# Inverse row products and transforms issued in pairs, behind every second tile of a product's upper half, with the second parity over two other PSUM banks

## The chip, the cores and the metric

The kernel runs on the 8 cores of one Trainium2 chip (trn2). Every core does its own images with the same program. The metric is the device time of the slowest core, in microseconds. The engines of a core are TensorE (PE; its weight loads are PEld), VectorE (DVE), ScalarE (ACT), GpSimd (POOL) and SyncE (SP), which issues the transfers. Each has its own queue of instructions, worked in order, and they wait for each other by semaphores.

## The reference

Sixteen images of 32 x 32 pixels with 384 channels go through two residual blocks. The first is what matters here:

```
x1 = x + conv(group_norm(x))
conv(x):
  h  = scale * relu(x @ w_pw1)**2 + bias          # 384 -> 768 channels
  f  = rfft2(h)                                    # over the 32 x 32 pixels
  f  = softshrink(relu(f @ w1 + b1) @ w2 + b2)     # complex, 8 blocks of 96 channels
  return (irfft2(f) + h) @ w_pw2                   # 768 -> 384 channels
```

The second block is a small convolution over a gated sum of four experts, for which the mean of x1 decides. Every core works through 6 images: 4 whose means it needs for the gates, and 2 of its own, whose result it writes.

## The kernel before, in words

A loop over the 6 images (`iteration(b)` on each engine, L828 for PE, L1004 for ACT, L1344 for DVE, L1535 for POOL) holds everything; the end of an image's inverse transform lies in the next image's iteration. The order of the work is written out by hand, engine by engine. An iteration goes through these stages:

- **First product.** `pw1(b, n)` (L572) makes 16 tiles of 128 pixels by 384 hidden channels, n = 0 to 7 for the lower half of the hidden channels and n = 8 to 15 for the upper half. Each is 9 matmuls (three terms of a split product, L586 to L588). Two banks of PSUM alternate, so a tile waits for the rectifier of the tile before the last. ACT rectifies (`relu`, L915, the instruction at L918), POOL squares (`square`, L1497, at L1502), and DVE turns two tiles into their sum and difference (`fold_rows`, L1067, at L1073 and L1075).
- **Transform.** `transform(b, tile, parity)` (L591, at L597) multiplies 128 channels of the folded hidden rows with a table of the two-dimensional transform; there are 6 channel tiles (0 to 2 of the lower half of the hidden channels, 3 to 5 of the upper) and two parities of the frequency. It needs all folded rows of its half. It fills two banks, `col_bank`, banks 4 and 5. ACT copies one bank (`fold_copy`, L930, at L935), DVE adds and subtracts the other (`fold`, L1077, at L1083 and L1085), and then the even parity is finished on DVE (`fold_even`, L1087, its instructions at L465 to L469 and L1096) and the odd one on POOL (`fold_odd`, L1504, the same lines). Tiles 0 to 2 come in the upper half of the first product, one parity behind each of the tiles n = 8 to 13 (`groups_beside`, L387); tiles 3 to 5 come in the next stage.
- **Inverse of the image before.** While b > 0, `inverse_rows(b - 1, n)` (L754, at L765), six pieces of 128 channels by 512 pixels, stand behind the same tiles n = 8 to 13, right behind the transform. Each fills one of four banks (`tail_bank`, banks 2, 3, 6 and 7). DVE adds a piece to x (`residual`, L1139, at L1145) and later takes its statistics (`bn_x1`, L1158, at L1150). Piece 0 waits for transfers through DRAM that regroup the rows.
- **Layers 1 and 2** (`layer1_x`, L602; `layer1_y`; `layer2_x`; `layer2_y`), in 8 units u, with the transforms of tiles 3 to 5 between them (`group_of`, L375), the first of them behind layer 1 of unit 0. Layer 1 alternates over banks 6 and 7.
- **Second product** and the way to the spectrum by columns (`columns`), whose result goes through DRAM.

On DVE, in the upper half, each turn n does the fold of its parity, `fold_even` if the parity is the even one, the residual of piece n - 8, and, when n is odd and under 15, `fold_rows` of tiles n - 1 and n. Behind turn 14 come the statistics of piece 0, behind turn 15 those of piece 1, the last `fold_rows`, the four other statistics and the fold of tile 3. On POOL the squares go in order, with `fold_odd` of tile 0 ahead of square 11, of tile 1 ahead of square 13 and of tile 2 behind square 15.

Of the kernel before, what the change touches and what calls it, by code (L numbers as in the profile page):

```python
# [8 lines left out]
ALU = mybir.AluOpType  # L9
# [4 lines left out]
P = 128  # L14
# [3 lines left out]
NT = TOK // P  # L18
RT = P // W
KC = C // P  # L20
# [156 lines left out]
def build(nc, x, w_pw1, star, mlp1_in, mlp2_in, w_pw2, c1w, c1b, clw, clb, c2, gate_w, gate_b, tables, stencils, out, at):  # L177
    with ExitStack() as ctx:
# [8 lines left out]
        front_bank, l2_bank, col_bank, l1_bank, small_bank = bank[0:2], bank[0:4] + bank[5:6], bank[4:6], bank[6:8], bank[4]  # L187
# [199 lines left out]
        def groups_beside(n):  # L387

            return [divmod(n - NT, 2)] if 0 <= n - NT < 2 * HT else []
# [175 lines left out]
        def _(pe):  # L565
# [25 lines left out]
            def transform(b, tile, parity):  # L591
# [3 lines left out]
                ge(pe, fold_sb, 4 * HT * b + 2 * tile + parity)  # L595
                for t in range(RT):
                    i = mm(col_bank[t // 2][:, t % 2 * 2 * NFOLD:(t % 2 + 1) * 2 * NFOLD],  # L597
# [4 lines left out]
            def layer1_x(b, u, i):  # L602
# [8 lines left out]
                if c >= 2:  # L611
                    pe.wait_ge(mid_sb, 3 * UNITS * b + c - 1)
                elif b > 0:
                    pe.wait_ge(x1_ready, 2 * KC * b)
# [139 lines left out]
            def inverse_rows(b, n):  # L754
# [7 lines left out]
                if n >= 4:  # L762
                    pe.wait_ge(x1_ready, 2 * KC * b + n - 3)
                for j in range(4):
                    i = mm(tail_of("pixels", n)[:, j * P:(j + 1) * P], regrouped[4 * half + j][:, k * P:(k + 1) * P],  # L765
# [62 lines left out]
            def iteration(b):  # L828
# [10 lines left out]
                for n in range(NT, 2 * NT):  # L839
# [3 lines left out]
                    for group in groups_beside(n):  # L843
                        transform(b, *group)
                    if tail and n - NT < 2 * KC:
                        inverse_rows(b - 1, n - NT)
# [65 lines left out]
        def _(act):  # L912
# [17 lines left out]
            def fold_copy(b, tile, parity):  # L930
# [4 lines left out]
                fn(folds[g % (2 * HT)][:, 2:4, :], col_bank[1][:, 0:2 * 2 * NFOLD].rearrange("p (a n) -> p a n", a=2),  # L935
# [68 lines left out]
            def iteration(b):  # L1004
# [6 lines left out]
                for n in range(NT, 2 * NT):  # L1011
                    relu(b, n)
                    for group in groups_beside(n):
                        fold_copy(b, *group)
# [49 lines left out]
        def _(dve):  # L1064
# [12 lines left out]
            def fold(b, tile, parity):  # L1077

                g = 2 * tile + parity
                first = col_bank[0][:, 0:2 * 2 * NFOLD].rearrange("p (a n) -> p a n", a=2)  # L1080
# [58 lines left out]
            def residual(b, n):  # L1139
# [5 lines left out]
                v.tensor_tensor(at_, tail_of("pixels", n)[:, :], at_, ALU.add).then_inc(x1_ready, 1)  # L1145
# [198 lines left out]
            def iteration(b):  # L1344
# [6 lines left out]
                for n in range(NT, 2 * NT):  # L1351
                    for tile, parity in groups_beside(n):
                        fold(b, tile, parity)
                        if parity == 0:
                            fold_even(b, tile)
                    if tail and n - NT < 2 * KC:
                        residual(b - 1, n - NT)
                    if n % 2 == 1 and n < 2 * NT - 1:
                        fold_rows(b, n)
                    if tail and n == 2 * NT - 2:  # L1360
                        bn_x1(b - 1, 0)
# [264 lines left out]
```

## Time and profile before

| what | value |
|---|---|
| median of 3 runs | 856.49 us (854.17 to 857.48) |
| the profiled execution | 857.5 us |
| its span, on the slowest core, core 5 | 855.3 us |
| spans of the 8 cores | 845.5 to 855.3 us |
| PE busy on core 5 | 779.6 us |
| DVE busy on core 5 | 583.2 us |
| POOL busy on core 5 | 389.5 us |
| ACT busy on core 5 | 308.6 us |

The span runs from a core's first to its last instruction. Times in the rows are microseconds from the span's start, on core 5 where no core is named. Of image b = 0 the upper half of the first product lies at 40.63 to 61.85, of image b = 1 at 177.06 to 201.84. A matmul with float32 operands stands as two instructions in the trace, so a transform of one parity is x8, and so is one piece of the inverse product. A busy time of PE counts pipelined matmuls whose ends are modelled; start to start is the better measure of it.

### The profile page before, as it was taken

The numbers are of one execution on the slowest core, as the hardware profiler recorded it, in microseconds if no ns is written. First come the engines' busy times: TensorE is split into PE (matmuls) and PEld (weight loads), VectorE is DVE, ScalarE is ACT, GpSimd is POOL, SyncE is SP. The second block draws the span as 40 slices with busy tenths as digits, with TensorE's granted clock in tenths as the row PEclk, the third lists the DMA queues.
The fourth block names the chain that finished last, engine by engine and source line by source line (L and its number), as shares of the span: only waits on it lengthen the run. The fifth ranks groups of instructions, "written<-read, shape, count | busy, mean of one in ns | idle before, by whom it ended". The sixth has DMA issues, their size and how long they took to land.

```text
span 855.3 us, 13299 instructions; the slowest of 8 cores (845.5 to 855.3 us)
## 1 busy us (share of the span) xinstructions
PE 779.6 (91%) x4834; PEld 662.3 (77%) x4834; DVE 583.2 (68%) x1419; ACT 308.6 (36%) x629; POOL 389.5 (46%) x554
## 2 busy tenths in 40 slices
PE   0899989999999999999999999999996999987986
PEld 0787659998769997779897779997776997765963
DVE  5676875457887367969277877388877377873474
ACT  2345441324452325443325443334431425442112
POOL 3347556146555246563346463455461346563000
PEclk9998998999999999999999999999997999988988
DMA  8402100410300601200602102402100700300003
GB/s 239 93 12 83 34 2 20 174 54 15 97 18 21 221 8 35 84 21 12 220 14 87 35 21 78 145 14 94 28 21 1 221 14 14 105 15 10 8 1 147
DMA packets 31668, 54.15 MB, mean 63 GB/s; under 512 B 9812, under 2 KB 21268, under 8 KB 31476
## 3 DMA queue, kind: packets, MB, share of 16 engines
q1 hardware_dynamic: 31604, 53.31, 21.1%
q8 instruction: 39, 0.64, 0.3%
q14 instruction: 25, 0.20, 0.1%
HBM read 32.25 MB, written 11.01 MB: 51 GB/s over the span
## 4 chain that ended last, share of the span: by engine, by line
PE 73%; DVE 15%; POOL 5%; ACT 3%; issue 2%; DMA 1%; SPq 0%; DVEq 0%; ACTq 0%; POOLq 0%
PE bank L597 7%; PE bank L681 6%; PE bank L617 6%; PE bank L682 6%; PE bank L683 6%; PE bank L586 5%; PE bank L588 5%; PE bank L587 5%; PE bank L627 4%; PE bank L660 4%; PE bank L765 3%; PE bank L725 3%; PE bank L647 3%; DVE stat L1150 2%; POOL mix_lo L1524 2%
## 5 line engine op out<-in xcount | busy, mean ns | idle before, releaser
L1502 POOL TENSOR_TENSOR hid<-hid 128x384 f32<-128x384 f32 x96 | 86.8, 904 | 194.5 <-ACT hid L918 194.5
L1517 POOL TENSOR_TENSOR mid_lo<-mid,mid_hi 128x288 fp32r<-128x288 f32 (+1 forms) x144 | 113.5, 793 | 130.7 <-ACT mid_hi L950 128.1
L681 PE MATMUL bank<-w_pw_hi,mix_hi 128*128 128x384 f32 x288 | 104.3, 362 | 19.0 <-POOL mix_lo L1524 10.5
L586 PE MATMUL bank<-w_pw_hi,xn_hi 128*128 128x384 f32 x288 | 102.9, 357 | 9.3 <-DVE xn_lo L1197 9.3
L1524 POOL TENSOR_TENSOR mix_lo<-mix_soft,mix_hi 128x512 fp32r<-128x512 f32 x72 | 90.0, 1289 | 42.0 <-ACT mix_hi L961 42.0
L682 PE MATMUL bank<-w_pw_lo,mix_hi 128*128 128x384 f32 x288 | 100.3, 348 | 0.0
L683 PE MATMUL bank<-w_pw_hi,mix_lo 128*128 128x384 f32 x288 | 100.3, 348 | 0.0
L617 PE MATMUL bank<-spec,w 96*128 96x288 f32 (+1 forms) x384 | 100.1, 404 | 0.0
L587 PE MATMUL bank<-w_pw_lo,xn_hi 128*128 128x384 f32 x288 | 97.6, 339 | 0.0
L588 PE MATMUL bank<-w_pw_hi,xn_lo 128*128 128x384 f32 x288 | 97.5, 339 | 0.0
L597 PE MATMUL bank<-tab,hid 128*128 128x136 f32 x576 | 83.6, 289 | 15.0 <-DVE hid L1075 8.1
L597 PEld LDWEIGHTS bank<-tab,hid 128*128 128x128 f32 x576 | 75.1, 193 | 28.3 <-issue 15.9
L918 ACT ACTIVATE hid<-bank 128x384 f32<-128x384 f32 x96 | 47.0, 491 | 132.8 <-PE bank L588 132.8
L1073 DVE TENSOR_TENSOR hid<-hid 128x384 f32<-128x384 f32 x48 | 28.1, 586 | 93.4 <-POOL hid L1502 93.4
L617 PEld LDWEIGHTS bank<-spec,w 96*128 96x128 f32 x384 | 70.6, 193 | 16.0 <-issue 4.2
L681 PEld LDWEIGHTS bank<-w_pw_hi,mix_hi 128*128 128x128 f32 x288 | 56.9, 197 | 25.8 <-issue 8.7
L948 ACT ACTIVATE mid<-bank,bias1x 128x288 f32<-128x288 f32 (+1 forms) x96 | 46.8, 487 | 81.9 <-PE bank L617 81.9
L1112 DVE SCALAR_TENSOR_TENSOR mix_soft<-bank,below_at,mix_soft 96x288 f32<-96x288 f32 (+1 forms) x144 | 71.6, 497 | 5.1
L1108 DVE SCALAR_TENSOR_TENSOR mix_soft<-bank,bias,spec 96x288 f32<-96x288 f32 (+1 forms) x144 | 70.4, 489 | 3.5 <-PE bank L660 3.4
L950 ACT ACTIVATE mid_hi<-mid 128x288 fp32r<-128x288 f32 (+1 forms) x144 | 62.0, 431 | 4.6
L586 PEld LDWEIGHTS bank<-w_pw_hi,xn_hi 128*128 128x128 f32 x288 | 55.0, 191 | 11.0 <-DVE xn_lo L1197 10.3
L647 PE MATMUL bank<-mid_hi,w2x_hi 128*96 128x288 f32 (+1 forms) x192 | 59.8, 311 | 3.5 <-POOL mid_lo L1517 2.5
(185 smaller groups left out, 1579.3 us busy)
## 6 DMA issues: line engine op xcount, KB each, us to landing
xin<-in_x SPq DMA_DIRECT2D x33, 512.0 KB, 5.5
by_row<-mix SPq DMA_DIRECT2D x40, 192.0 KB, 2.7
spec<-by_row SPq DMA_DIRECT2D x40, 192.0 KB, 3.8
spec<-spec SPq DMA_DIRECT2D x36, 136.0 KB, 2.3
mix_soft<-spec SPq DMA_DIRECT2D x36, 72.0 KB, 2.0
mix_soft<-spec SPq DMA_DIRECT2D x36, 64.0 KB, 2.0
x_last<-in_x SPq DMA_DIRECT2D x3, 512.0 KB, 6.6
out<-xin SPq DMA_DIRECT2D x6, 256.0 KB, 2.3
```

The costliest lines, as they stand in the source:

```text
L586: mm(o, hi, w_pw1_hi[:, k, cols], start=(k == 0), stop=False)
L587: mm(o, hi, w_pw1_lo[:, k, cols], start=False, stop=False)
L588: i = mm(o, xn_lo[:, k, t], w_pw1_hi[:, k, cols], start=False, stop=(k == KC - 1))
L597: i = mm(col_bank[t // 2][:, t % 2 * 2 * NFOLD:(t % 2 + 1) * 2 * NFOLD], hid_m[m][:, 2 * t + 1 - parity, j * P:(j + 1) * P], fold_table_sb ...
L617: t = mm(o, w1_of[r][:, kb, 0:P], spec[:, slot(kb), r, lo:hi], start=(r == 0), stop=(r == 1))
L647: mm(o, w2x_hi[:, kb, cols], upper, start=True, stop=False)
L681: mm(o, hi, w_pw2_hi[:, k, :], start=(k == 0), stop=False)
L682: mm(o, hi, w_pw2_lo[:, k, :], start=False, stop=False)
L683: t = mm(o, lo, w_pw2_hi[:, k, :], start=False, stop=(k == 2 * HT - 1))
L1502: g.tensor_tensor(r, r, r, ALU.mult).then_inc(square_sb, 1)
L1517: g.tensor_tensor(mid_lo[at_], mid[at_], mid_hi[u // 4][at_], ALU.subtract).then_inc(mid_lo_sb, 1)
L1524: g.tensor_tensor(kept_of(mix_lo[tile], half), kept_of(mix_soft[tile], half), kept_of(mix_hi[:, tile], half), ALU.subtract).then_inc(mix_s ...
```

## The change

- The transforms and the inverse products stand behind every second tile only, n = 9, 11 and 13 (`pair_beside`). Behind such a tile come, on PE, both inverse products of a pair (pieces 2i and 2i + 1) and then both parities of transform tile i. They stood singly behind n = 8 to 13, the transform first.
- For tiles 0 to 2 the second parity goes over banks 6 and 7 (`columns_bank`), so a transform there waits for the fold of the same parity of the tile before, and no longer for the fold right before it.
- The inverse products have banks 2 and 3 only (`pixel_bank`), except for the last image, so a piece waits for the residual of the piece before the last.
- On ACT both copies stand behind the rectifier of the odd tile.
- On DVE a pair's order is: both folds, `fold_even`, both residuals, `fold_rows`. The statistics of pieces 0 and 1 both stand behind turn 14; nothing stands between them in either kernel.
- Layer 1 of unit 0 waits for the sixth fold, where it waited for the last residual.
- On POOL the order stays as it was.

```diff
@@ -184,7 +184,7 @@
         bank = [ctx.enter_context(nc.psum_tensor(f"bank{i}", [P, 512], F32)) for i in range(8)]
-        front_bank, l2_bank, col_bank, l1_bank, small_bank = bank[0:2], bank[0:4] + bank[5:6], bank[4:6], bank[6:8], bank[4]
+        front_bank, l2_bank, l1_bank, small_bank = bank[0:2], bank[0:4] + bank[5:6], bank[6:8], bank[4]
         pw2_bank = {4: bank[6], 5: bank[7], 6: bank[0], 7: bank[1], 0: bank[3], 1: bank[2], 2: bank[5], 3: bank[5]}
@@ -384,9 +384,16 @@
         def freed_by(n):
             return max((m for m in range(n) if l2_at(m) == l2_at(n)), default=-1)
-        def groups_beside(n):
-            return [divmod(n - NT, 2)] if 0 <= n - NT < 2 * HT else []
+        def pair_beside(n):
+            return [(n - NT) // 2] if n % 2 and 0 <= (n - NT) // 2 < HT else []
+        def columns_bank(tile, parity):
+            return bank[6:8] if tile < HT and parity else bank[4:6]
+        def pixel_bank(b, n):
+            return bank[2 + n % 2] if b < NI - 1 else tail_of("pixels", n)
         def spec_places(b, tile, parity):
@@ -592,9 +599,9 @@
                 m, j = divmod(tile, HT)
                 pe.wait_ge(hid_ready, NT * b + RT * (m + 1))
-                ge(pe, fold_sb, 4 * HT * b + 2 * tile + parity)
+                ge(pe, fold_sb, 4 * HT * b + 2 * tile + parity - (tile < HT))
                 for t in range(RT):
-                    i = mm(col_bank[t // 2][:, t % 2 * 2 * NFOLD:(t % 2 + 1) * 2 * NFOLD],
+                    i = mm(columns_bank(tile, parity)[t // 2][:, t % 2 * 2 * NFOLD:(t % 2 + 1) * 2 * NFOLD],
                            hid_m[m][:, 2 * t + 1 - parity, j * P:(j + 1) * P],
@@ -610,8 +617,8 @@
                 if c >= 2:
                     pe.wait_ge(mid_sb, 3 * UNITS * b + c - 1)
-                elif b > 0:
-                    pe.wait_ge(x1_ready, 2 * KC * b)
+                else:
+                    pe.wait_ge(fold_sb, 4 * HT * b + 2 * HT)
                 o = l1_bank[c % 2][:, 0:hi - lo]
@@ -759,10 +766,11 @@
                     pe.wait_ge(back_sb[0], NT // 2)
                     pe.wait_ge(back_sb[1], NT // 2)
-                if n >= 4:
-                    pe.wait_ge(x1_ready, 2 * KC * b + n - 3)
+                banks = 2 if b < NI - 1 else 4
+                if n >= banks:
+                    pe.wait_ge(x1_ready, 2 * KC * b + n + 1 - banks)
                 for j in range(4):
-                    i = mm(tail_of("pixels", n)[:, j * P:(j + 1) * P], regrouped[4 * half + j][:, k * P:(k + 1) * P],
+                    i = mm(pixel_bank(b, n)[:, j * P:(j + 1) * P], regrouped[4 * half + j][:, k * P:(k + 1) * P],
                            table("row_inv"), start=True, stop=True)
@@ -840,10 +848,11 @@
                     if (b, n) == (0, NT):
                         pe.wait_ge(setup_dve, 4)
-                    for group in groups_beside(n):
-                        transform(b, *group)
-                    if tail and n - NT < 2 * KC:
-                        inverse_rows(b - 1, n - NT)
+                    for i in pair_beside(n):
+                        for half in range(2) if tail else ():
+                            inverse_rows(b - 1, 2 * i + half)
+                        for parity in range(2):
+                            transform(b, i, parity)
                 if not tail:
@@ -932,7 +941,7 @@
                 ge(act, spec_sb[parity], 2 * HT * b + tile + 1 - HT)
                 act.wait_ge(spec_ps, 4 * HT * b + g + 1)
-                fn(folds[g % (2 * HT)][:, 2:4, :], col_bank[1][:, 0:2 * 2 * NFOLD].rearrange("p (a n) -> p a n", a=2),
+                fn(folds[g % (2 * HT)][:, 2:4, :], columns_bank(tile, parity)[1][:, 0:2 * 2 * NFOLD].rearrange("p (a n) -> p a n", a=2),
                    ACT.Copy).then_inc(copy_sb, 1)
@@ -1010,8 +1019,9 @@
                 for n in range(NT, 2 * NT):
                     relu(b, n)
-                    for group in groups_beside(n):
-                        fold_copy(b, *group)
+                    for i in pair_beside(n):
+                        for parity in range(2):
+                            fold_copy(b, i, parity)
                     if not tail and n == NT + 5:
@@ -1077,7 +1087,7 @@
             def fold(b, tile, parity):
                 g = 2 * tile + parity
-                first = col_bank[0][:, 0:2 * 2 * NFOLD].rearrange("p (a n) -> p a n", a=2)
+                first = columns_bank(tile, parity)[0][:, 0:2 * 2 * NFOLD].rearrange("p (a n) -> p a n", a=2)
                 to, done = folds[g % (2 * HT)], 4 * HT * b + g + 1
@@ -1142,7 +1152,7 @@
                     dve.wait_ge(x_again, 16 * KC * (b + 1))
                 at_ = x_of(b)[:, k, by_half(half)]
-                v.tensor_tensor(at_, tail_of("pixels", n)[:, :], at_, ALU.add).then_inc(x1_ready, 1)
+                v.tensor_tensor(at_, pixel_bank(b, n)[:, :], at_, ALU.add).then_inc(x1_ready, 1)
             def bn(src, n, ready, count, done):
@@ -1349,16 +1359,16 @@
                 fold_rows(b, NT - 1)
                 for n in range(NT, 2 * NT):
-                    for tile, parity in groups_beside(n):
-                        fold(b, tile, parity)
-                        if parity == 0:
-                            fold_even(b, tile)
-                    if tail and n - NT < 2 * KC:
-                        residual(b - 1, n - NT)
+                    for i in pair_beside(n):
+                        for parity in range(2):
+                            fold(b, i, parity)
+                        fold_even(b, i)
+                        for half in range(2) if tail else ():
+                            residual(b - 1, 2 * i + half)
                     if n % 2 == 1 and n < 2 * NT - 1:
                         fold_rows(b, n)
-                    if tail and n == 2 * NT - 2:
-                        bn_x1(b - 1, 0)
+                    for i in range(2) if tail and n == 2 * NT - 2 else ():
+                        bn_x1(b - 1, i)
                 for u in range(UNITS + 1):
@@ -1380,7 +1390,6 @@
                     if tail:
                         if u == 0:
-                            bn_x1(b - 1, 1)
                             fold_rows(b, 2 * NT - 1)
@@ -1537,9 +1546,9 @@
                     square(b, n)
                 for n in range(NT, 2 * NT):
-                    for tile, parity in groups_beside(n - 2):
-                        if parity and n < 2 * NT - 1:
-                            fold_odd(b, tile)
+                    for i in pair_beside(n - 2):
+                        if i < HT - 1:
+                            fold_odd(b, i)
                     square(b, n)
```

## Rows read from the trace of the kernel before

**Rows 1.** The chain that ended last, share of the span by engine.

```profile
PE 73%; DVE 15%; POOL 5%; ACT 3%; issue 2%; DMA 1%; SPq 0%; DVEq 0%; ACTq 0%; POOLq 0%
```

**Rows 2.** Waits of PE: us in total, times, longest us.

```profile
PE bank L597 <- DVE hid L1075: 8.1, 7, 1.3
PE bank L597 <- DVE mix L1085: 6.8, 12, 0.7
```

**Rows 3.** Stretches: us, busy by engine, granted clock, DMA; images 0 and 1.

```profile
40.63:61.85 21.22, 19.39 (x121) 17.75 (x121) 16.25 (x41) 8.27 (x17) 11.36 (x20) 1.00 0.13 47
177.06:201.84 24.78, 23.67 (x170) 23.35 (x169) 18.60 (x49) 6.31 (x14) 11.44 (x21) 1.00 0.05 12
```

**Rows 4.** PE in order of time, image 1: start us, us, instructions [wait].

```profile
179.89 1.19 PE L597 MATMUL bank<-tab,hid 128*128 128x136 f32 x8 [1.11 <-DVE hid L1075]
...
183.38 1.09 PE L597 MATMUL bank<-tab,hid 128*128 128x136 f32 x8
184.30 1.05 PE L765 MATMUL bank<-tab,spec 128*128 128x128 f32 x8
185.11 0.42 PE L586 MATMUL bank<-w_pw_hi,xn_hi 128*128 128x384 f32 x1
...
186.76 1.09 PE L597 MATMUL bank<-tab,hid 128*128 128x136 f32 x8
...
200.28 0.34 PE L586 MATMUL bank<-w_pw_hi,xn_hi 128*128 128x384 f32 x1
...
205.08 1.19 PE L597 MATMUL bank<-tab,hid 128*128 128x136 f32 x8
...
208.72 1.05 PE L597 MATMUL bank<-tab,hid 128*128 128x136 f32 x7 [0.72 <-DVE mix L1085]
```

**Rows 5.** ACT in order of time, image 1.

```profile
183.58 0.49 ACT L918 ACTIVATE hid<-bank 128x384 f32<-128x384 f32 x1 [2.00 <-PE bank L588]
184.56 0.40 ACT L935 ACTIVATE mix<-bank 128x272 f32<-128x272 f32 x1 [0.50 <-PE bank L597]
```

**Rows 6.** DVE in order of time, image 1.

```profile
182.56 0.51 DVE L465 TENSOR_TENSOR spec<-mix 128x136 f32<-128x136 f32 x2
...
183.41 0.22 DVE L469 TENSOR_TENSOR spec<-mix 128x68 f32<-128x68 f32 x1
...
183.80 0.68 DVE L1145 TENSOR_TENSOR xin<-bank,xin 128x512 f32<-128x512 f32 x1
184.99 0.44 DVE L1083 TENSOR_TENSOR mix<-bank,mix 128x272 f32<-128x272 f32 x1 [0.52 <-ACT mix L935]
...
185.83 0.68 DVE L1145 TENSOR_TENSOR xin<-bank,xin 128x512 f32<-128x512 f32 x1
186.43 0.55 DVE L1073 TENSOR_TENSOR hid<-hid 128x384 f32<-128x384 f32 x1
...
199.94 0.55 DVE L1073 TENSOR_TENSOR hid<-hid 128x384 f32<-128x384 f32 x1
...
203.46 0.81 DVE L1073 TENSOR_TENSOR hid<-hid 128x384 f32<-128x384 f32 x1 [1.19 <-POOL hid L1502]
...
208.13 0.44 DVE L1085 TENSOR_TENSOR mix<-bank,mix 128x272 f32<-128x272 f32 x1
```

**Rows 7.** POOL in order of time, images 0 and 1.

```profile
46.89 0.86 POOL L1502 TENSOR_TENSOR hid<-hid 128x384 f32<-128x384 f32 x1 [2.80 <-ACT hid L918]
...
184.15 0.82 POOL L1502 TENSOR_TENSOR hid<-hid 128x384 f32<-128x384 f32 x1 [3.62 <-ACT hid L918]
```

**Rows 8.** DVE in order of time, image 0.

```profile
46.99 0.85 DVE L469 TENSOR_TENSOR spec<-mix 128x68 f32<-128x68 f32 x1
```

**Rows 9.** A stretch of image 0 on core 5, columns as in rows 3.

```profile
66.95:73.70 6.75, 6.27 (x20) 5.55 (x21) 4.51 (x9) 2.08 (x6) 6.75 (x9) 0.50 0.53 172
```

**Rows 10.** A stretch of image 0 on core 4.

```profile
66.90:70.30 3.40, 3.40 (x13) 3.04 (x14) 3.37 (x6) 0.40 (x1) 3.40 (x4) 0.50 0.06 15
```

**Rows 11.** A stretch of image 0 on core 0.

```profile
65.40:68.80 3.40, 2.88 (x16) 2.32 (x16) 3.37 (x7) 1.70 (x4) 3.40 (x5) 1.00 0.12 27
```

## The prediction

> **What bounds the kernel now.** I read the chain that ended last first: 73% of the span is PE and 15% is DVE [rows 1], so time is won by closing PE's waits, and lost by opening new ones. Next I read who makes PE wait. The change touches two of those lines, both of them a transform (L597): it waits 8.1 us in all for the folded hidden rows of `fold_rows` (L1075) and 6.8 us for DVE's `fold` (L1085) to empty its two banks [rows 2]. Then I read the upper half itself. In the first image it takes 21.22 us, in a later one 24.78 us, at a granted clock of 1.00 [rows 3]. PE's order of work in a later image shows one wait there, 1.11 us ahead of the first transform. After that tile, transform and inverse product follow each other without one: a period is 3.38 us (183.38 to 186.76), of which the transform has 0.92 and a tile alone is 1.56 (200.28 to 201.84) [rows 4]. So PE works at its own rate there, and pairing can win only what is waiting.
>
> **What the change can win.** First image (no inverse products): the work is 8 tiles of 1.56 and 6 transforms of 0.92, 18.0 us, against 21.22 [rows 3, 4]. The 3.2 us between them are waits for the hidden rows and, ahead of nearly every other transform, for the fold of the transform before it, since all share two banks. Afterwards the first transform stands one tile later (its rows are folded by then) and each parity has its own banks, whose fold has a whole pair, 4.96 us, to end in. Gain 3.2 us. Later images: two tiles and six periods are 3.12 + 20.28 = 23.40, against 24.78: gain at most 1.38 us each.
>
> **What it adds, in each of the five later images.** The residuals move behind both folds and `fold_even` on DVE, and the inverse products get two banks for four. So the first inverse product of a pair waits for the first residual of the pair before. Worked from the end of a pair's last transform: ACT's copy starts 0.26 later (184.30 to 184.56) and takes 0.40 [rows 5]; DVE's fold starts at 0.69 (184.99) and hands over 0.84 later (185.83); `fold_even` takes 1.24 (182.56 to 183.80); the residual 0.68; the semaphore to PE 0.15 (fold's end 208.57 to PE's 208.72) [rows 4, 6]. That is 3.60 us. PE covers it with two tiles, 1.65 behind a transform (185.11 to 186.76) and 1.56, so 3.21 us [rows 4]. The wait is 0.4 us, and some 0.1 us to refill the array, as the transform behind the 1.11 us wait took that much longer than the next one (1.19 for 1.09) [rows 4]. Twice in an image: 1.0 us. Bounds 0.8 and 1.2.
>
> The larger cost is behind the last pair. Call T the start of layer 1 (201.84 before) [rows 3]. On DVE the last pair leaves, behind the end of the last transform (T - 3.21): 0.69 + 0.84 + 1.24 + two residuals of 0.60 (185.83 to 186.43) = 3.97, so `fold_rows` of tiles 12 and 13 starts at T + 0.76, where it started at T - 1.90 (199.94). It and the two statistics behind it (`bn_x1` of pieces 0 and 1, whose DVE order doesn't change) took 2.34 us, to the idle 1.19 us that ended at 203.46. Now they end at T + 3.10, and the last `fold_rows` (tiles 14 and 15), which began at T + 1.62, begins there [rows 6]. Until tile 3's transform started behind it was 1.62 us (203.46 to 205.08), its two halves running beside GpSimd's `fold_odd`; alone a half is 0.55 for the 0.81 of the first, so 1.2 us is the least [rows 4, 6]. The transform of tile 3 starts at T + 4.3 to T + 4.7, then, where it was T + 3.24. One more collision is possible: `fold_rows` at T + 0.76 meets GpSimd's square of tile 15, which starts 0.20 + 0.49 + 0.08 = T + 0.77 [rows 5, 7]. What such a meeting costs DVE one row shows: 0.85 for an operation that takes 0.22 elsewhere, 0.63 more [rows 6, 7, 8]. Upper end T + 5.35. I take T + 4.95, between the two dearer cases, since the two starts are 0.01 us apart and `fold_odd` follows the square at once: 1.7 us later (1.05 to 2.1). All of PE's queue stands behind that transform: layer 1's second half-spectrum, layer 2, the mixing. The next transform's own wait of 0.72 us stays, since its fold stands behind the same DVE work.
>
> Sum for a later image: -1.38 + 1.0 + 1.7 = +1.3 us (bounds +0.5 and +1.9). Five of them +6.5, less 3.2 of the first image: +3.3 us (-0.7 to +6.3).
>
> **Edits at nothing.** The copies on ACT change places with nothing but a rectifier that comes 1.6 us later. GpSimd's order (squares, `fold_odd`) is as it was. Layer 1's new wait (all six folds of the upper half) is over 1.6 us ahead of T. SP issues the same transfers in the same order. In the first image ACT converts weights behind turn 13, and layer 1 needs them; both move up together, so what waits for them stays as it is. A later image's first inverse product comes 0.7 us earlier (177.06 + 3.12, against 179.89 + 0.1 + 0.92) [rows 3, 4]; it showed no wait for its loads where it stood, so a wait there is at most 0.7 us, and I take none.
>
> The profiled execution took 857.5 us (span 855.3): 857.5 + 3.3 + 5.0 = 865.8. The median of the three runs, 856.49, is 1.0 lower, so 865 on that scale.
>
> **A rule against the trace.** The operation that took 0.85 for 0.22 ran against a GpSimd square that began 0.10 us before it, and ended 0.09 after it [rows 7, 8]. The Trainium skill, SBUF — State Buffer, Who interferes with whom, says that VectorE, with two SBUF inputs, and GpSimd hold a port pair for a whole instruction and the later one is blocked; by that rule, this trace agrees. It is the mechanism of the second rival.
>
> **Rivals.**
> 1. *No drop of the clock*, and costs near their lower bounds: -0.7 to +3.3 us, 856 to 860. For it: core 0 at 1.00 after its longest wait [rows 11].
> 2. *GpSimd's square gets in ahead of `fold_even`.* The last long operation of `fold_even` (L469) starts 0.85 into it (183.41), so 0.69 + 0.84 + 0.85 = 2.38 behind the last transform; the square of the next tile starts at 1.65 + 0.77 = 2.42 [rows 4 to 7]. DVE is ahead by 0.04 us, less than these sums are good for. If the square wins, 0.63 us more falls on both residual waits and on the last `fold_rows`: +1.9 an image, +9.5 in all, 874.
> 3. *Faster: the cover holds.* It decides where the first residual of a pair lands: within 3.21 us of the last transform, with tile 3's transform at T + 3.24, PE keeps both gains, -3.2 - 5 x 1.38 = -10.1 us, 846. Against it is the 3.60 us chain, each link of it a row; for it only that sums across engines could be off by some tenths.
>
> **How the numbers follow.** Forecast (waits as summed, clock dropping in most images) 0.45; rival 1 0.25; rival 2 0.20; rival 3 0.10. A measurement of this kernel tells about 0.5% (4.3 us) from no change. The forecast and rival 2 lie over that, rival 1 within, rival 3 under: slower 0.65, same 0.25, faster 0.10. The range reaches down to 855, under the lower bound of rival 1, and up to 878: rival 2's 874 and some longer drops of the clock. It leaves out rival 3 and rival 2 with 2.7 us of clock in every image. The forecast's own range is 861 to 870.
>
> **What would show it.** Right: no wait ahead of the first transform; waits of about 0.4 us at L765 for the residual (L1145), two an image; tile 3's transform starting near T + 4.95 behind a wait of 1.5 to 2 us for L1075, and a granted clock of 0.50 behind it; the first image's upper half near 18 us. Wrong: the wait at tile 3's transform missing or under 1 us (the DVE sum is off), waits at L765 near 1.1 us (rival 2), or the loss of the later images given back before the image's end.

## The result and the profile after

The changed kernel took 863.52 us, the median of 4 runs (861.22 to 864.20), beside 855.33 for the kernel before on the same chip: ratio 1.0089 (95% interval 1.0057 to 1.012). That is 8.2 us slower, against a forecast of 8.5 to the median. The later images are alike (in all 40 the upper half takes 24.33 to 24.35 us, and tile 3's transform starts 5.06 or 5.07 us behind it), so image 1 stands for them.

The chain that ended last, after, by engine [rows 1]:

```profile
PE 69%; DVE 20%; POOL 4%; ACT 3%; issue 2%; DMA 1%; SPq 0%; DVEq 0%; ACTq 0%; POOLq 0%
```

PE gave 4 points of it to DVE, which took 5. Which wait that is, the waits of PE tell (us in total, times, longest) [rows 2]:

```profile
PE bank L604 <- DVE hid L1085: 10.5, 6, 1.8
...
PE bank L604 <- DVE mix L1095: 3.4, 7, 0.7
...
PE bank L773 <- DVE xin L1155: 2.0, 10, 0.2
```

L604 is the transform (L597 before), L1085 `fold_rows`, L1095 the fold, L773 the inverse product, L1155 the residual. The wait for the fold was halved (6.8 to 3.4), ten new ones of 0.2 came, two for each later image (0.37 us each from start to start, as told below), and the wait for hidden rows grew from 8.1 to 10.5 us though it comes one time less. Where it sits, the stretches of core 3 say (us, busy of PE, PEld, DVE, ACT, POOL, granted clock, DMA share, GB/s) [rows 3]:

```profile
39.47:57.51 18.04, 18.04 (x121) 18.04 (x121) 13.77 (x40) 8.27 (x17) 11.72 (x20) 1.00 0.04 14
...
172.54:196.88 24.34, 23.94 (x169) 23.30 (x169) 14.84 (x44) 6.32 (x14) 12.60 (x21) 1.00 0.05 12
196.88:201.95 5.07, 3.23 (x18) 1.82 (x17) 5.00 (x9) 3.32 (x7) 4.45 (x9) 1.00 0.00 0
201.95:206.38 4.43, 4.43 (x16) 3.92 (x17) 3.42 (x9) 1.18 (x3) 2.10 (x3) 0.61 0.14 31
202.30:205.70 3.40, 3.40 (x13) 3.00 (x12) 3.07 (x9) 0.53 (x2) 1.75 (x3) 0.50 0.18 41
```

The first image's upper half fell from 21.22 to 18.04. That of image 1 fell from 24.78 only to 24.34. The stretch from T (196.88) to tile 3's transform grew from 3.24 to 5.07, with DVE busy throughout, and the next one, to the transform behind it, from 3.64 (205.08 to 208.72 in [rows 4]) to 4.43, 3.40 us of it at clock 0.50. PE in order of time, image 1, core 3:

```profile
182.78 2.05 PE L773 MATMUL bank<-tab,spec 128*128 128x128 f32 x16 [0.20 <-DVE xin L1155]
184.67 2.02 PE L604 MATMUL bank<-tab,hid 128*128 128x136 f32 x16
186.44 0.43 PE L593 MATMUL bank<-w_pw_hi,xn_hi 128*128 128x384 f32 x1
...
190.02 2.05 PE L773 MATMUL bank<-tab,spec 128*128 128x128 f32 x16 [0.20 <-DVE xin L1155]
...
198.92 1.19 PE L634 MATMUL bank<-spec,w 96*64 96x288 f32 x8
201.95 1.88 PE L604 MATMUL bank<-tab,hid 128*128 128x136 f32 x8 [1.84 <-DVE hid L1085]
203.62 2.93 PE L624 MATMUL bank<-spec,w 96*128 96x256 f32 x8
206.38 1.09 PE L604 MATMUL bank<-tab,hid 128*128 128x136 f32 x8
```

The wait ahead of the first transform is gone. The 1.84 us wait stands at T + 5.07, and the eight matmuls behind it took 1.88 us where they took 1.19. The next transform has no wait left: the slow clock ate the 0.72. What tile 3's transform waited for, DVE and then POOL in order of time show [rows 6, 7]:

```profile
181.66 0.22 DVE L476 TENSOR_TENSOR spec<-mix 128x68 f32<-128x68 f32 x1
...
189.28 1.28 DVE L1155 TENSOR_TENSOR xin<-bank,xin 128x512 f32<-128x512 f32 x2
...
196.51 1.28 DVE L1155 TENSOR_TENSOR xin<-bank,xin 128x512 f32<-128x512 f32 x2
197.71 1.18 DVE L1083 TENSOR_TENSOR hid<-hid 128x384 f32<-128x384 f32 x1
198.92 0.71 DVE L1085 SCALAR_TENSOR_TENSOR hid<-hid 128x384 f32<-128x384 f32 x1
199.56 1.27 DVE L1160 BATCH_NORM_STATS2 stat<-xin 128x6 f32<-128x512 f32 x2
200.76 0.53 DVE L1083 TENSOR_TENSOR hid<-hid 128x384 f32<-128x384 f32 x1
201.33 0.57 DVE L1085 SCALAR_TENSOR_TENSOR hid<-hid 128x384 f32<-128x384 f32 x1
```

```profile
181.62 0.94 POOL L1511 TENSOR_TENSOR hid<-hid 128x384 f32<-128x384 f32 x1 [4.37 <-ACT hid L927]
...
197.65 0.82 POOL L1511 TENSOR_TENSOR hid<-hid 128x384 f32<-128x384 f32 x1 [0.62 <-ACT hid L927]
198.43 1.54 POOL L472 TENSOR_TENSOR spec<-mix 128x136 f32<-128x136 f32 x2
```

DVE runs without a gap from the last pair's folds to the last `fold_rows`: two residuals, `fold_rows` of tiles 12 and 13 from T + 0.83, two statistics (L1160), the last `fold_rows` from T + 3.88. The first `fold_rows` lies beside POOL's square of tile 15 and `fold_odd`, 1.85 us for both halves (197.71 to 199.56); the last one has POOL's short operations beside it, 0.53 and 0.57 for its halves.

Over the eight cores the transform behind tile 3's came 3.64 us after it in 10 of 40 later images and 4.27 us or more after it in 30; before it was 3.64 in all 40. The account for a mean core: -3.2 (first image) + 5 x (-0.44 + 1.83) + 30/40 x 5 x 0.8 = +6.8 us, against 6.2 measured.

### The profile page after: what moved, and what is told of

It is laid out like the page before. It is cut to its first block, busy times and chain, and to the rows that moved or that the text cites. A ratio compares the mean times of both kernels' runs of the same rounds, so it can differ in the third digit from the quotient of the medians.

```text
span 861.7 us, 13298 instructions; the slowest of 8 cores (855.9 to 861.7 us)
## 1 busy us (share of the span) xinstructions
PE 786.7 (91%) x4834; PEld 669.0 (78%) x4834; DVE 577.8 (67%) x1419; ACT 308.9 (36%) x629; POOL 399.8 (46%) x554
## 4 chain that ended last, share of the span: by engine, by line
PE 69%; DVE 20%; POOL 4%; ACT 3%; issue 2%; DMA 1%; SPq 0%; DVEq 0%; ACTq 0%; POOLq 0%
PE bank L624 7%; PE bank L688 6%; PE bank L690 6%; PE bank L689 6%; PE bank L604 6%; PE bank L634 4%; PE bank L593 4%; PE bank L595 4%; PE bank L594 4%; PE bank L667 4%; PE bank L773 4%; PE bank L732 3%; PE bank L654 3%; DVE mix L1093 2%; POOL mix_lo L1533 2%
## 5 line engine op out<-in xcount | busy, mean ns | idle before, releaser
L1526 POOL TENSOR_TENSOR mid_lo<-mid,mid_hi 128x288 fp32r<-128x288 f32 (+1 forms) x144 | 115.3, 804 | 138.9 <-ACT mid_hi L959 136.2
L624 PE MATMUL bank<-spec,w 96*128 96x288 f32 (+1 forms) x384 | 104.9, 419 | 0.0
L604 PE MATMUL bank<-tab,hid 128*128 128x136 f32 x576 | 81.4, 291 | 13.9 <-DVE hid L1085 10.5
L604 PEld LDWEIGHTS bank<-tab,hid 128*128 128x128 f32 x576 | 74.7, 197 | 22.8 <-DVE hid L1085 13.6
L1083 DVE TENSOR_TENSOR hid<-hid 128x384 f32<-128x384 f32 x48 | 30.9, 644 | 86.7 <-POOL hid L1511 86.7
L624 PEld LDWEIGHTS bank<-spec,w 96*128 96x128 f32 x384 | 74.1, 202 | 17.3 <-issue 4.2
L1093 DVE TENSOR_TENSOR mix<-bank,mix 128x272 f32<-128x272 f32 x72 | 31.3, 435 | 60.0 <-ACT mix L944 59.8
L944 ACT ACTIVATE mix<-bank 128x272 f32<-128x272 f32 x72 | 28.6, 398 | 104.0 <-PE bank L604 103.7
```

Of the source, the lines that this page charges most:

```text
L604: i = mm(columns_bank(tile, parity)[t // 2][:, t % 2 * 2 * NFOLD:(t % 2 + 1) * 2 * NFOLD], hid_m[m][:, 2 * t + 1 - parity, j * P:(j + 1) * P],
L624: t = mm(o, w1_of[r][:, kb, 0:P], spec[:, slot(kb), r, lo:hi], start=(r == 0), stop=(r == 1))
L1526: g.tensor_tensor(mid_lo[at_], mid[at_], mid_hi[u // 4][at_], ALU.subtract).then_inc(mid_lo_sb, 1)
```

## The experiments

The theory: DVE's order decides. The residuals stand behind folds and `fold_even`, so the last `fold_rows`, which PE needs for tile 3, comes late; the banks cost or gain little by themselves. The rivals are the banks, the clock and PE's new order. In the diffs, lines are of the changed kernel unless said otherwise.

**Residuals ahead of the folds** (`e1_residual_first`), in DVE's loop:

```diff
                     for i in pair_beside(n):
+                        for half in range(2) if tail else ():
+                            residual(b - 1, 2 * i + half)
                         for parity in range(2):
                             fold(b, i, parity)
                         fold_even(b, i)
-                        for half in range(2) if tail else ():
-                            residual(b - 1, 2 * i + half)
```

> The changed kernel with one edit on DVE: a pair's two residuals stand ahead of its folds and fold_even, where they stood behind. My theory (the loss is DVE's order: residuals behind folds delay the next pair's inverse products and push the last fold_rows back): the residuals fall into DVE's idle time while PE does the transforms, so the waits at the inverse products go (upper half of a later image 23.4 us for 24.35), tile 3's transform starts at T + 3.3 to T + 3.9 for T + 5.06, and the clock stays at 1.00 behind it. That is 3 us an image, 13 to 15 us in all: about 849 us, 5 to 8 under the kernel before. Rival (the pairing on PE, or two banks for four, costs by itself): the upper half stays near 24.3 and the time within 2 us of the changed kernel.

Measured: 846.27 us, ratio to before 0.9877 (0.9863 to 0.989). PE of core 0 at tile 3 of image 1:

```profile
198.78 1.19 PE L604 MATMUL bank<-tab,hid 128*128 128x136 f32 x8 [0.55 <-DVE hid L1085]
199.81 1.89 PE L624 MATMUL bank<-spec,w 96*128 96x256 f32 x8
202.43 1.17 PE L604 MATMUL bank<-tab,hid 128*128 128x136 f32 x8 [0.72 <-DVE mix L1095]
```

Its stretches:

```profile
171.40:194.80 23.40, 23.40 (x170) 23.40 (x169) 17.16 (x46) 6.31 (x14) 12.61 (x21) 1.00 0.06 13
```

The upper half is 23.40, with PE busy through all of it and no wait for a residual: a residual needs only PE's inverse product, which is done before the two transforms begin, and they take 1.77 us (184.67 to 186.44 above). Tile 3 waits 0.55 instead of 1.84, and in none of the 40 later images does the clock drop there. So the order on DVE, not the pairs and not the banks, made the change slower. By the same account as above the gain on the kernel before is 3.2 + 5 x (1.38 - 0.54) = 7.4; the mean of the spans fell 9.7 (851.8 to 842.1). The other 2.3 us lie in stages that the edit does not touch. On a mean core they are 0.98 us behind image 2, 0.55 behind image 4 and 0.78 behind image 5, each counted from the transform behind tile 3's on; in the first and the last of these a mean core lost 1.07 and 1.33 us less to the clock at 0.50 than before. Why it stayed up there is not shown.

**Residuals between folds and `fold_even`** (`e2_even_last`):

```diff
                         for parity in range(2):
                             fold(b, i, parity)
-                        fold_even(b, i)
                         for half in range(2) if tail else ():
                             residual(b - 1, 2 * i + half)
+                        fold_even(b, i)
```

> The changed kernel with one edit on DVE: both residuals stand between the folds and fold_even. The chain from a pair's last transform to its first residual loses fold_even's 1.24 us and is 2.4 us against a cover of 3.2; DVE's work ahead of the last fold_rows stays the same. My theory of two separate costs: upper half 23.4 us for 24.35, T to tile 3's transform 5.0 to 5.1 us as it was, clock drop as it was, so 4.5 to 5 us under the changed kernel, about 858.5. Rival (DVE's work as a whole is the bound, and a wait taken away comes back at tile 3): T to tile 3's transform grows to 6.0 and the time stays within 1 us.

Measured: 856.6 us, ratio 0.9999 (0.999 to 1.0008). The upper half is 23.40 and tile 3 waits as in the changed kernel (core 0):

```profile
199.74 1.60 PE L604 MATMUL bank<-tab,hid 128*128 128x136 f32 x8 [1.89 <-DVE hid L1085]
201.13 3.21 PE L624 MATMUL bank<-spec,w 96*128 96x256 f32 x8
204.18 1.09 PE L604 MATMUL bank<-tab,hid 128*128 128x136 f32 x8
```

So the two costs are separate. The one for the residual (0.94 an image) goes with `fold_even` ahead of it; the one at tile 3 follows the sum of DVE's work behind the last transform, which is the same here. The clock dropped in 24 of 40 images.

**The clock by itself** (`e3_fill_wait`): nine matmuls of the first product's shape, into bank 2, ahead of tile 3's transform in each later image. Their result is not used.

```diff
+            def fill(b):
+                pe.wait_ge(x1_ready, 2 * KC * (b - 1) + 5)
+                for k in range(KC):
...
+                    mm(bank[2][:, 0:HM], hi, w_pw1_hi[:, k, 0:HM], start=(k == 0), stop=False)
...
                     if not last:
                         layer1_y(b, u)
+                    if tail and u == 0:
+                        fill(b)
```

> The changed kernel with nine matmuls more in each later image, a copy of one tile's work into a free bank, in PE's queue right ahead of tile 3's transform, where it waits 1.84 us; their result is not used. My theory (the wait brings the clock down, and the lower clock costs 0.8 us an image in itself): tile 3's transform starts at T + 5.06 as before, the clock stays at 1.00, the way from it to the next transform is 3.64 us for 4.4, so 3 to 4 us under the changed kernel, about 860. Rival (the 0.8 us is DVE's or GpSimd's and has nothing to do with the clock): the way stays 4.4 and the time the same, or up to 1.5 us longer for the work added.

Measured: 861.38 us, ratio 1.005 (1.0037 to 1.0064). Stretches of core 0:

```profile
195.57:200.63 5.06, 4.99 (x26) 3.33 (x26) 4.99 (x9) 3.32 (x7) 4.44 (x9) 1.00 0.00 0
200.63:204.27 3.64, 2.92 (x16) 2.39 (x17) 3.43 (x9) 1.88 (x5) 2.65 (x4) 1.00 0.17 38
```

Tile 3 comes as late as in the changed kernel (5.06), but behind it the clock stays at 1.00, the stretch is 3.64 with its 0.72 us wait back, and that in all 40 images. The 0.8 us is the clock's, and here it is the idle wait that brings it: with PE busy in it the clock stayed up. The mean of the spans, 855.5, is 2.5 below the changed kernel's; 30/40 x 5 x 0.8 is 3.0.

**The banks alone** (`e4_banks_alone`): the kernel before, with its single tiles and its DVE order, over the changed banks.

```diff
-                ge(pe, fold_sb, 4 * HT * b + 2 * tile + parity)
+                ge(pe, fold_sb, 4 * HT * b + 2 * tile + parity - (tile < HT))
...
-                    i = mm(col_bank[t // 2][:, t % 2 * 2 * NFOLD:(t % 2 + 1) * 2 * NFOLD],
+                    i = mm(columns_bank(tile, parity)[t // 2][:, t % 2 * 2 * NFOLD:(t % 2 + 1) * 2 * NFOLD],
...
-                    i = mm(tail_of("pixels", n)[:, j * P:(j + 1) * P], regrouped[4 * half + j][:, k * P:(k + 1) * P],
+                    i = mm(pixel_bank(b, n)[:, j * P:(j + 1) * P], regrouped[4 * half + j][:, k * P:(k + 1) * P],
...
```

> The kernel before with the banks of the change alone: second parity over banks 6 and 7, inverse products over banks 2 and 3, everything in the order of before. My theory: the first image keeps its first wait of 1.2 us and loses the waits for the fold before, 19.3 us for 21.22; later images stay at 24.78 with no wait at the inverse products, since single turns leave their residuals a whole turn of 3.4 us; so 1.9 us under the kernel before, about 853.5. Rival (two banks for four cost the inverse products by themselves): waits at the inverse products of some 0.2 to 0.5 us each, and 2 us or more over the kernel before.

Measured: 853.45 us, ratio 0.9955 (0.9942 to 0.9969). The first image's upper half on core 0:

```profile
39.10:58.93 19.83, 18.45 (x122) 17.87 (x121) 15.90 (x40) 8.61 (x17) 11.64 (x20) 1.00 0.08 34
```

It is 19.83 us, the later images are as before (24.78, 3.24, 3.64) and no inverse product in them waits. Two banks for the inverse products cost nothing in this order; the second pair of banks wins 1.4 us of the first image's 3.2. The mean of the spans fell by more, 3.3 (851.8 to 848.5): behind T of the first image tile 3's transform came 0.35 us earlier and the next one another 0.41, with the clock at 1.00 there on all cores, where seven of eight had 0.50 before. The changed kernel does not have this gain; the rest of the 3.3 is not traced.

**Pairs over the old banks** (`e5_pairs_old_banks`):

```diff
         def columns_bank(tile, parity):
-            return bank[6:8] if tile < HT and parity else bank[4:6]
+            return bank[4:6]
...
         def pixel_bank(b, n):
-            return bank[2 + n % 2] if b < NI - 1 else tail_of("pixels", n)
+            return tail_of("pixels", n)
...
-                ge(pe, fold_sb, 4 * HT * b + 2 * tile + parity - (tile < HT))
+                ge(pe, fold_sb, 4 * HT * b + 2 * tile + parity)
...
```

> The changed kernel's order with the banks of the kernel before: all transforms over banks 4 and 5, inverse products over four banks. My theory: the second parity of a pair now waits for the fold of the first, 0.2 + 0.4 + 0.95 + 0.15 = 1.7 us, once a pair: first image 18.04 + 5.1 = 23.1 us, a later image's upper half 23.4 + 5.1 = 28.5 (no waits at the inverse products, four banks), tile 3's transform at T + 5.1 as in the changed kernel: some 25 us over it, 885 to 890. Rival (banks don't matter once the work is paired): within 3 us of the changed kernel.

Measured: 886.00 us, ratio 1.0337 (1.0324 to 1.0351). PE of core 0, image 1:

```profile
182.70 1.16 PE L604 MATMUL bank<-tab,hid 128*128 128x136 f32 x8 [1.59 <-DVE mix L1095]
...
205.06 2.18 PE L624 MATMUL bank<-spec,w 96*128 96x288 f32 x8 [0.89 <-DVE xin L1155]
```

```profile
175.12:205.06 29.94, 24.28 (x169) 23.47 (x169) 15.89 (x46) 6.80 (x15) 13.02 (x22) 1.00 0.05 10
```

Three waits of 1.59 us for the fold of the first parity, and 0.89 at layer 1, which here waits for the last residual: the upper half grows to 29.94; of what that is over the expectation, 0.89 is the wait at layer 1, which I had not counted. Behind each other without a tile between, the two parities need banks of their own; pairs pay only with the banks.

**Statistics later.** With the residuals first, tile 3 still waits 0.55 us and the next transform 0.72, for DVE's work. So the six statistics and the aggregate were moved behind the folds of units 1 to 3, once together with the residuals first (`e6_first_and_late`) and once in the changed kernel's order (`e7_late`):

```diff
-                    for i in range(2) if tail and n == 2 * NT - 2 else ():
-                        bn_x1(b - 1, i)
...
-                            for n in range(2, 2 * KC):
-                                bn_x1(b - 1, n)
-                            aggregate(b - 1, bn2, mv2)
...
                         fold_even(b, group[0])
+                    if tail and 1 <= u <= 3:
+                        for i in range(2 * (u - 1), 2 * u):
+                            bn_x1(b - 1, i)
+                        if u == 3:
+                            aggregate(b - 1, bn2, mv2)
```

> Residuals ahead of the folds as in e1, and the six statistics with their aggregate moved from around the last fold_rows to behind the folds of units 1 to 3, two each. My theory: with the statistics out of the way tile 3's transform starts at T + 3.24 to T + 3.3 (e1: 3.78), the next one follows in 2.9 to 3.1 us (e1: 3.64) since its fold stands right behind the last fold_rows; the statistics meet idle time of DVE later. 1.1 us an image, 5 us in all: 840 to 842. Rival (DVE is the bound from there on, and the statistics only come back as waits for folds or layer 2's banks in units 1 to 4): the way from the second of these transforms to the second product grows from 45.1 by 1 us or more, and the time stays at 846.

> The changed kernel with the statistics moved late as in e6, the residuals where the change has them. My theory (what tile 3 waits for is DVE's queue ahead of the last fold_rows): the upper half stays at 24.35 with its waits at the inverse products; without the two statistics, 1.3 us, the last fold_rows starts earlier but beside fold_odd, so tile 3's transform is at T + 4.2 for 5.06, the next one follows in 2.9 to 3.1 for 4.4, and the clock stays at 1.00 in most images: 2 to 2.5 us an image, 852 to 854. Rival (the wait is GpSimd's, by its squares and fold_odd): T + 5.06 stays.

Measured: 862.50 us, ratio 1.0063 (1.0051 to 1.0075), and 875.79 us, ratio 1.0238 (1.0221 to 1.0255). Both missed my numbers by some 20 us. The stages that I had summed came out (tile 3 at T + 3.49 and T + 4.16, the next transform 2.78 later in both), but they were not where it ended. PE and DVE of the first of the two, core 0, some 20 us further on:

```profile
218.15 1.17 PE L604 MATMUL bank<-tab,hid 128*128 128x136 f32 x8 [1.62 <-DVE mix L1095]
...
226.95 0.33 PE L654 MATMUL bank<-mid_hi,w2x_hi 128*96 128x256 f32 x1 [0.63 <-DVE spec L1122]
```

```profile
215.01 1.28 DVE L1160 BATCH_NORM_STATS2 stat<-xin 128x6 f32<-128x512 f32 x2
...
217.56 0.44 DVE L1095 TENSOR_TENSOR mix<-bank,mix 128x272 f32<-128x272 f32 x1
```

and the same transform with the residuals first alone:

```profile
218.20 1.05 PE L604 MATMUL bank<-tab,hid 128*128 128x136 f32 x7 [0.46 <-DVE mix L1095]
```

That image began 0.1 us earlier with the statistics late (its T is 0.1 us earlier), and PE was 1.2 us ahead at the second transform; at 218 both stand at the same place. DVE sets the time there too, so PE lost at once what it had won, and the statistics behind unit 3 left waits of 0.63 and three of 0.41 at L654, where the kernel with the residuals first alone has one of 0.16 and one of 0.41. In the stretch from the second transform to the second product DVE has 107 instructions for the 98 that stand there when the six statistics and the aggregate's three come earlier, and it takes 47.87 us for 45.14 (the second line is of the kernel told next, core 0 too):

```profile
201.18:249.05 47.87, 43.92 (x318) 33.33 (x317) 40.96 (x107) 23.39 (x52) 24.83 (x43) 1.00 0.18 52
```

```profile
199.10:244.24 45.14, 43.65 (x317) 33.30 (x317) 37.16 (x98) 23.39 (x52) 24.86 (x43) 1.00 0.19 55
```

In the mean of the 40 later images this stage grew from 45.6 us with the residuals first alone to 48.5, so by 15 us a core, for 5 x (0.29 + 0.86) = 5.8 us won ahead of it. The mean of the spans grew 13.3 (842.1 to 855.4); the 4 us left over are not traced. My rival for this run had the stage growing, by 1 us or more, but not the loss that came of it.

In the other kernel the same row of waits was followed by 13.70 us at half clock (core 0), and the stage took 53.68 us:

```profile
228.90:242.60 13.70, 13.49 (x61) 10.54 (x61) 5.34 (x16) 2.67 (x6) 2.17 (x3) 0.50 0.37 108
```

**Statistics into DVE's gaps** (`e8_stats_in_gaps`). Residuals first left DVE idle for 0.73 us ahead of each pair's folds. Pieces 0 to 3 have their statistics there: one behind a pair's residuals, one behind its `fold_rows`; 4 and 5 stay.

```diff
+                        for half in range(2) if tail else ():
+                            residual(b - 1, 2 * i + half)
+                        if tail and i < HT - 1:
+                            bn_x1(b - 1, 2 * i)
...
-                        for half in range(2) if tail else ():
-                            residual(b - 1, 2 * i + half)
...
-                    for i in range(2) if tail and n == 2 * NT - 2 else ():
-                        bn_x1(b - 1, i)
+                    for i in pair_beside(n) if tail else ():
+                        if i < HT - 1:
+                            bn_x1(b - 1, 2 * i + 1)
...
-                            for n in range(2, 2 * KC):
+                            for n in range(4, 2 * KC):
```

> Residuals ahead of the folds as in e1, and the statistics of pieces 0 to 3 earlier instead of later: one behind a pair's residuals and one behind its fold_rows, where e1 leaves DVE idle 0.7 us and 0.2 us a pair. Pieces 4 and 5 stay behind the last fold_rows. My theory (DVE's work between T and tile 3's folds is what PE waits for, and DVE has room only ahead of T): upper half 23.40 as in e1, tile 3's transform at T + 3.2 to T + 3.3 (e1: 3.78), the next one 2.8 to 3.0 later (e1: 3.64), the way from there to the second product 45.1 as in e1. 1.2 to 1.4 us an image: 839.5 to 841. Rival (room ahead of T is no room, each statistics operation there pushes the folds or the next residuals back): upper half 23.8 or more, or the way to the second product over 46, and no gain on 846.3.

Measured: 843.07 us (841.77 to 848.56), ratio 0.9807 (0.9765 to 0.9848). On this chip the kernel before had a median of 860.95 us and scattered more than on the others (856.41 to 863.89), which flatters the ratio; still its lowest run lies over the highest here. PE and then DVE of core 0:

```profile
196.31 1.19 PE L604 MATMUL bank<-tab,hid 128*128 128x136 f32 x8 [0.27 <-DVE hid L1085]
197.34 1.89 PE L624 MATMUL bank<-spec,w 96*128 96x256 f32 x8
199.10 1.17 PE L604 MATMUL bank<-tab,hid 128*128 128x136 f32 x8
```

```profile
194.70 0.82 DVE L1083 TENSOR_TENSOR hid<-hid 128x384 f32<-128x384 f32 x1 [0.72 <-POOL hid L1514]
```

The upper half stays at 23.40, tile 3 comes at T + 3.49, the next transform 2.78 later with no wait, and the way from there to the second product keeps its 45.14. It beats both kernels. T + 3.49 is what the late statistics reached too, and not the T + 3.2 to 3.3 that I expected of both: DVE is now free ahead of the last `fold_rows` and waits 0.72 us for POOL's square of tile 15 (L1514), in the late kernel as here (0.72). So at this place GpSimd sets the time now. Its account is 3.2 + 5 x (1.38 - 0.25 + 0.86) = 13.1 us under before; the mean of the spans fell 12.8 (851.8 to 839.0). The time is 2 us over my expectation. One of them is the 0.2 us an image by which tile 3 comes later than I expected; the other may be that I had started from the kernel with residuals first, and so from its 2.3 us that the account does not hold, which is not shown.

**The changed kernel again** (`e9_change_again`), beside it, unaltered.

> The changed kernel itself, unaltered, on the chip of e8. Every theory expects its first ratio again, 1.006 to 1.012 of the kernel before; per image 24.35 us in the upper half and T + 5.06 for tile 3's transform, and a lower clock behind that in most images but not in every one.

Measured: 864.95 us, the median of nine runs (863.44 to 871.07), ratio 1.0076 (1.0039 to 1.0112) between the means, as both kernels scatter on this chip; the stages are the same, 24.34 and 5.06, and the clock dropped in 29 of 40 images.

## Why the prediction was right or wrong

- *First image, 3.2 us:* 18.04 measured for 18.0. The banks alone win 1.4 of it, the pairs the rest.
- *Later images, gain at most 1.38 from 23.40:* with the residuals first the upper half is exactly 23.40. "PE works at its own rate there" held.
- *The residual's wait, 0.4 + 0.1 twice:* both terms held. The view shows a wait of 0.20 because it counts from the modelled end of the tile's last matmul; by the starts the chain of 3.60 us was 3.58 (186.44 to 190.02), so 0.37 over the cover of 3.21. Behind the wait a pair took 3.66 us (182.78 to 186.44) for the 3.55 of the first pair, which waits for nothing (175.66 to 179.21): the other 0.1. Against the upper half of 23.40 the cost is 0.94 an image, 0.47 each. So the cover did fail, and the third rival with it.
- *The last `fold_rows`:* `fold_rows` of tiles 12 and 13 started at T + 0.83 for T + 0.76, the last one at T + 3.88 for T + 3.10, tile 3's transform at T + 5.07 for T + 4.95, behind 1.84 us for 1.8. The way there was not the one I had summed. I charged the meeting with GpSimd to either `fold_rows` and let it be split; it fell wholly on the first, which with the two statistics took 3.05 us (197.71 to 200.76) for 2.34, and the last needed 1.19 us to PE's start, its least.
- *The clock, 1.0 us in all five images:* mis-sized. It was 0.8 in three images of four. 3.40 us at half clock lose 1.7; the 0.72 wait and the slower start behind a wait (1.17 for 1.09) take 0.8 back, which leaves 0.9, near what was measured. The filler shows that it is the clock. So the term is 3.0 us on a mean core, not 5.0.
- *"The next transform's own wait of 0.72 us stays":* it stays where the clock stays (10 of 40 images, and all with the filler) and is gone where it falls; I had used it both ways.
- *The sum:* for a mean core +6.8 by stages for +8.3 forecast; the profiled execution took 863.75 us for the 865.8 forecast. Between the profiled executions the slowest core's span grew by 6.4 us (855.3 to 861.7), near the mean core's 6.2. The 8.2 us between the medians is larger since the runs before scatter from 854.0 to 857.48, and the profiled one is the highest of them. That 8.2 stands beside 8.5 is in part luck: the clock's term was 2 us too large, and this scatter hides it.
- *Rival 2, the square ahead of `fold_even`:* my two starts were 0.04 us apart, and here the order turned over: the square's recorded start is 181.62, the DVE operation's 181.66. Still DVE took its 0.22 and the square 0.94. The rival's price was not paid. With the statistics in the gaps it was paid at one pair of this image, as the last section shows.
- *Rival 1, no drop:* fell. The filler shows the waits without the drop: 861.38, over the rival's 856 to 860.
- *My expectations for the late statistics* made the error that the prediction had avoided: they summed the stage and had no row to show that what was moved behind it would meet idle time of DVE.

## What to carry to other kernels

When an engine's work is grouped, follow the engine that serves it and ask what stands ahead of the one operation that the next stage needs; here exchanging two lines on VectorE turned 8 us lost into 10 won. Put work that nobody waits for into gaps that the trace shows as idle, not "later": behind a place where the same engine sets the time again, a gain is given back at once. A wait that leaves TensorE idle can have a second price behind it, here the clock in 30 of 40 images, and a filler in the wait measures it by itself.

## What the runs showed of the hardware

A GpSimd square and VectorE's operation with two SBUF inputs (0.22 us alone) met with two outcomes. With the statistics in the gaps, VectorE and then GpSimd on core 0:

```profile
185.26 0.23 DVE L475 TENSOR_TENSOR spec<-mix 128x68 f32<-128x68 f32 x1
185.40 0.86 DVE L476 TENSOR_TENSOR spec<-mix 128x68 f32<-128x68 f32 x1
```

```profile
185.27 0.90 POOL L1514 TENSOR_TENSOR hid<-hid 128x384 f32<-128x384 f32 x1 [2.39 <-ACT hid L927]
```

The square began 0.13 us ahead of the operation, which took 0.64 us longer than alone. In the changed kernel `fold_rows`, begun 0.06 us behind a square (197.71 and 197.65 above), took 1.18 us for its first half, where the next one took 0.53. One that began 0.04 us ahead (181.62 and 181.66) did not: the operation took its 0.22, and the square 0.12 us more than the 0.82 of 197.65. The Trainium skill, SBUF — State Buffer, Who interferes with whom, says that issue order decides which of the two blocks; by that rule the first two pairs agree, and the third does so only if recorded starts 0.04 us apart do not tell the order of issue, which no run here shows.

Of the granted clock: a wait of 1.84 us was followed by 0.50 for 3.4 us (6.8 us in one) in 30 of 40 images, one of 0.55 us (with 0.72 us behind it) in none, and one filled with nine matmuls in none. The length of a wait does not decide alone: with the pairs over the old banks the clock stayed at 1.00 through the upper halves of all 40 later images, with three waits of 1.59 us in each, while the 1.3 us ahead of tile 3 in the first image of the kernel before was followed by 0.50 on seven of eight cores.
